# Counting an adjacency matrix: one register load per tile in place of one per sixteen tiles

### What does this kernel compute?

```python
# src, dst: (53125,), dst sorted ascending; x: (3125, 64); edge_attr: (53125, 32)
def _sage_layer(h, src, dst, W_self, W_neigh, b, n_nodes):      # layers 1, 2
    agg = jax.ops.segment_sum(h[src], dst, num_segments=n_nodes)
    deg = jax.ops.segment_sum(jnp.ones(...), dst, num_segments=n_nodes)
    return h @ W_self + (agg / jnp.maximum(deg, 1.0)) @ W_neigh + b
# layer 3: the same mean with W_l, W_r and relu
# layers 4 to 6: Tx1 = segment_sum(w[:, None] * x[row], col); x = norm(x @ W0.T + Tx1 @ W1.T + b)
# layers 7 to 11: msg = mlp(x)[src] * mlp(edge_attr); agg = segment_sum(msg, dst); x = layernorm(x + agg * res_w)
```

### What was edited?

The load of the sixteen places at the head of each round is taken out on both engines. In its place each of the sixteen tiles begins with a load of its own single place, ahead of that tile's waits.

```diff
                 def copy_counts(i):
 
                     ring = SLOTS * QUAD
-                    _, first = nc.values_load_multi_w_load_instructions(
-                        first_i[0:1, bass.ds(i * ring, ring)], engines=[act.engine], min_val=0, max_val=NODES - 1,
-                        bass_reorder=False,
-                        skip_runtime_bounds_check_because="the narrow program's tiles begin at real nodes")
                     for j in range(ring):
                         at = j % SLOTS * BANK
+                        _, first = nc.values_load_multi_w_load_instructions(
+                            first_i[0:1, bass.ds(i * ring + j, 1)], engines=[act.engine], min_val=0, max_val=NODES - 1,
+                            bass_reorder=False,
+                            skip_runtime_bounds_check_because="the narrow program's tiles begin at real nodes")
                         act.wait_ge(counted, i * ring + (j + 1))
                         wait(act, added, i * ring + j)
-                        nc.scalar.activation(adj[:, :, bass.ds(first[j], SPAN)],
+                        nc.scalar.activation(adj[:, :, bass.ds(first[0], SPAN)],
...
                 def count_edges(i):
 
                     ring = SLOTS * QUAD
-                    _, carry = nc.values_load_multi_w_load_instructions(
-                        carry_i[0:1, bass.ds(i * ring, ring)], engines=[pe.engine], min_val=0, max_val=NO_CARRY,
-                        bass_reorder=False, skip_runtime_bounds_check_because="it is a place in a ring of keys")
                     for j in range(ring):
+                        _, carry = nc.values_load_multi_w_load_instructions(
+                            carry_i[0:1, bass.ds(i * ring + j, 1)], engines=[pe.engine], min_val=0, max_val=NO_CARRY,
+                            bass_reorder=False, skip_runtime_bounds_check_because="it is a place in a ring of keys")
...
-                            of = both[:, bass.ds(carry[j], KEYS)].rearrange("p (c n) -> p c n", n=SPAN)[:, :, 0]
+                            of = both[:, bass.ds(carry[0], KEYS)].rearrange("p (c n) -> p c n", n=SPAN)[:, :, 0]
```

### Where does the old version spend its time?

How to read it: one execution, slowest core, us unless ns; L and a number is a source line. 1 busy time by engine, 2 the same in 40 slices (tenths; PEclk the granted TensorE clock), 3 DMA queues, 4 the chain that set the end, 5 groups by cost and what they waited for, 6 DMA issues and landing times.

```text
span 2599.9 us, 62392 instructions
## 1 busy us (share of the span) xinstructions
PE 2065.3 (79%) x23497; PEld 1666.0 (64%) x23498; DVE 1835.4 (71%) x2922; ACT 1117.4 (43%) x1936; POOL 1434.9 (55%) x1403
## 2 busy tenths in 40 slices
PE   2566658985788477777776899969997899969995
PEld 0233347985788356566654788848886788848884
DVE  8666668766432678888887777757776777767776
ACT  3666641011101233333333566646664566646663
POOL 1777775005775045554553477727774477727774
PEclk9999998987898689999998999979998899989997
DMA  6111111000110123232222243414442243414441
GB/s 226 21 25 24 21 25 24 1 0 13 27 26 13 40 79 96 87 96 88 93 90 86 80 130 130 136 38 135 135 130 95 83 135 128 133 48 131 131 132 55
DMA packets 229815, 207.04 MB, mean 80 GB/s; under 512 B 135891, under 2 KB 144339, under 8 KB 228539
## 3 DMA queue, kind: packets, MB, share of 16 engines
q1 hardware_dynamic: 216251, 196.33, 25.3%
q0 software_dynamic: 13312, 7.27, 1.3%
HBM read 151.39 MB, written 52.13 MB: 78 GB/s over the span
## 4 chain that ended last, share of the span: by engine, by line
PE 59%; DVE 20%; ACT 10%; issue 7%; ACTq 2%; POOL 2%; DVEq 0%; DMA 0%; SPq 0%; POOLq 0%
PE e_ps L1220 14%; PE agg_ps L1017 12%; PE agg_ps L1236 10%; PE agg_ps L1255 10%; PE z_ps L1212 8%; ACT adj L914 7%; DVE adj L1844 2%; DVE adj L1834 2%; DVE adj L1816 2%; DVE adj L1823 2%; PE e_ps L1127 1%; PE z_ps L1275 1%; DVE outs L1627 1%; ACT adj L868 1%; POOL adj L699 1%
## 5 line engine op out<-in xcount | busy, mean ns | idle before, releaser
L699 POOL TENSOR_TENSOR adj<-adj 128x512 f32<-128x512 f32 x410 | 449.4, 1096 | 393.2 <-ACT adj L854 378.6
L704 POOL TENSOR_TENSOR adj<-adj 128x512 bf16<-128x512 f32 x410 | 446.4, 1089 | 303.5 <-ACT adj L860 303.5
L670 POOL DMA_INDIRECT slots<-staged,slot_at x416 | 452.3, 1087 | 184.7 <-issue 130.5
L1220 PE MATMUL e_ps<-adj 128*128 128x128 f32 x3280 | 465.5, 286 | 24.8 <-DVE adj L1823 24.7
L854 ACT ACTIVATE adj<-adj 128x512 bf16<-128x512 f32 x410 | 258.3, 630 | 471.2 <-DVE adj L1816 471.2
L1807 DVE TENSOR_TENSOR adj<-e_ps,adj 128x512 f32<-128x512 f32 x410 | 283.5, 692 | 244.8 <-PE e_ps L1220 242.9
L1220 PEld LDWEIGHTS e_ps<-adj 128*128 128x128 f32 x3280 | 406.5, 195 | 68.8 <-DVE adj L1823 68.8
L1255 PEld LDWEIGHTS agg_ps<-adj 128*128 128x128 fp8e4 x3280 | 276.3, 101 | 203.2 <-issue 188.7
L1823 DVE SCALAR_TENSOR_TENSOR adj<-adj 128x512 f32<-128x512 f32 x410 | 368.8, 900 | 36.3 <-ACT adj L847 36.1
L1017 PE MATMUL agg_ps<-parts,adj 128*128 128x194 bf16 (+1 forms) x3750 | 338.9, 253 | 67.0 <-ACT parts L945 67.0
L1255 PE MATMUL agg_ps<-adj 128*128 128x192 bf16 x3280 | 362.5, 254 | 26.8 <-POOL adj L704 26.8
(11 more groups left out here) (236 smaller groups left out, 1842.9 us busy)
## 6 DMA issues: line engine op xcount, KB each, us to landing
adj<-turned_attr SPq DMA_DIRECT2D x164, 256.0 KB, 3.0
adj<-hot_sources SPq DMA_DIRECT2D x164, 256.0 KB, 3.5
adj<-hot_targets_in SPq DMA_DIRECT2D x164, 256.0 KB, 2.7
slots<-cat SPq DMA_DIRECT2D x8, 1394.0 KB, 17.8
adj<-slots SPq DMA_DIRECT2D x41, 272.0 KB, 3.2
turned_attr<-adj SPq DMA_DIRECT2D x41, 256.0 KB, 3.4
hot_sources<-adj SPq DMA_DIRECT2D x41, 256.0 KB, 2.0
hot_targets_in<-adj SPq DMA_DIRECT2D x41, 256.0 KB, 2.0
```

Of the source, the lines that this page charges most:

```text
L670: nc.gpsimd.indirect_dma_start(out=slots, out_offset=bass.IndirectOffsetOnAxis(ap=slot_at[:, t:t + 1], axis=0), in_=staged[:, k % 2, j, :] ...
L699: nc.gpsimd.tensor_tensor(rest_u[:, u % 2, :, :], msg_u[:, u % 2, :, :], parts_u[:, u % 3, :, 0, :], ALU.subtract).then_inc(rest_done, 1)
L704: nc.gpsimd.tensor_tensor(parts_u[:, u % 3, :, 2, :], rest_u[:, u % 2, :, :], parts_u[:, u % 3, :, 1, :], ALU.subtract).then_inc(low_done, 1)
L1220: last = nc.tensor.matmul(e_ps[:, n % 2, j * P:(j + 1) * P], act_u[:, n % 2, j * P:(j + 1) * P], WE2[:, l, :, :], start=True, stop=True)
```

### How fast was the old version?

| what | value |
|---|---|
| median of 3 runs | 2601.95 us (2601.78 to 2603.2) |
| profiled execution, its own time | 2601.66 us |
| span in the profile | 2599.9 us |
| PE busy, share of the span | 2065.3 us, 79% |
| DVE busy | 1835.4 us, 71% |
| ACT busy | 1117.4 us, 43% |
| POOL busy | 1434.9 us, 55% |
| share of the chain that ended last, copies at L914 | 7% |

### What did the forecast say?

ScalarE's copies bound the stage before, PE after: 0.32 + 0.49 + 0.2 is about 1.0 us per tile, times 416 gives 416 us against 279, +137 us. Forecast 2740 us, 8 times in 10 between 2690 and 2800.

### Faster or slower?

New time over old: 1.0265, so slower.

The kernel got slower: 2672.31 us median (2669.27 to 2674.58, 4 runs) against 2602.57 us; the ratio is 1.0265, with a 95% interval of 1.0247 to 1.0283. That is about 70 us; the prediction had 138 us.

What follows compares the result with a forecast made beforehand.

Steps and rivals of the forecast that it cites:

- ScalarE sets the pace before, with a head of about 1 us per round: Adjacency count before the change: ScalarE's copies set the pace, and a sixteen-register load of 1.02 us delays them once a round.
- Most of a load is a fixed latency, so a single one costs 0.49 us: Register loads on both engines: sixteen single ones cost about 7.8 us per round in place of 1.1.
- the prediction's own sum: PE tile in the adjacency count: 0.32 plus 0.49 plus some 0.2, about 1.0 us; times 416 against 279, +137 us.
- PE's other costs of about 0.2 us per tile: PE tile in the adjacency count: some 0.2 us for address, register work and gaps, beside 0.32 and the load.
- The load stops the sequencer: Each engine's sequencer works in order, and each single load stands ahead of its own tile's waits; 0.49 us per load.
- ScalarE's loads hide beside PE's: Adjacency count: ScalarE's load overlaps its copy, four banks let engines run side by side, and slower PE sets the pace.
- 0.86 us for ScalarE's tile: ScalarE tile after the change: 0.07 us issue, 0.05 address, 0.49 load, 0.25 to next copy; at this pace alone +80 us.
- Nearly all of it passes to the end: After the adjacency count: the next stage waits for the last copy, so nearly all of +137 us reaches the kernel's end.
- The way to a faster kernel, with all loads hidden and 26 us of round heads gone: Loads hide wholly under copies and matmuls, round heads go (26 x 1.0 us): about 2576 us; chance of faster 0.03.
- PE's 0.32 us per tile: PE in the adjacency count: the next tile follows 0.32 us after the first weight load, a term in PE's tile.

### Why the direction was right and the size was not

The main cause of the measured 70 us is PE's sequencer. In the changed kernel 415 of 416 tiles have a register load of 299 ns (median) on PE (the first tile has no carry), and the sequencer issues nothing while it runs. A PE tile that took 0.32 us when nothing held it up now takes 0.80, with the load and the register work beside it. So PE takes over the pace from ScalarE, and the stage that builds the adjacency matrix grows from 278.7 to 348.6 us. With PE's loads alone made single the kernel took 2669.7 us, as with the full change; with ScalarE's alone it took 2590.5 us, less than the 2601.1 us of the kernel before. Going through the prediction's steps:

- **ScalarE sets the pace before, with a head of about 1 us per round: right.** With ScalarE's loads made single and PE left alone, the stage fell by 11.7 us and the kernel by 10.5 us.
- **Most of a load is a fixed latency, so a single one costs 0.49 us: this is the step that failed.** Each tile does pay a fixed part again, so the sign was right, but the term for a single load in the PE tile was too large. The prediction took 0.49 us for it, from the only single loads in the trace, those of a flag near the kernel's start. The new loads take 299 ns on PE. The difference of 0.19 us, times 416, is 79 us. With 0.30 in place of 0.49, the prediction's own sum gives 0.82 us per tile, 341 us for the stage and +62 us in place of +137. The flag's load still takes 497 ns in the changed kernel, so it was no price for these. Why it is slower stays open; the early place in the kernel is not the reason, as one of the new loads on PE that started at 56.9 us, 3.7 us after the flag's, took 0.31 us. The reading behind the term fails too. A line through one register at 0.299 us and sixteen at 1.106 gives 0.054 us per register and 0.25 us fixed (an estimate from two points), so the fixed part is less than a quarter of the large load. Even the flag's 0.49 us gives 0.45 of 1.106. Sixteen single loads take 4.8 us a round, not 7.8, against 1.1 for the large one.
- **PE's other costs of about 0.2 us per tile: about right.** A tile in the loop is 0.80 us; less 0.32 and 0.30 that leaves 0.18, of which 0.05 is the address operation. In the unrolled first round, which has no such operation, early tiles took 0.50 us, less than 0.32 and 0.30 together, so the 0.32 must hold register work of the loop too, or a part of the load was hidden there; the runs do not say which.
- **The loop's end on PE: not costed.** It takes 1.29 us in place of 0.80, 25 times, 12 us. With tiles of 0.80 us (the sum above has 0.82) that brings the stage to about 345 of the 348.6 us measured; single loads of up to 0.47 us are among what is left.
- **The load stops the sequencer: right.** With each load moved one tile ahead of its use the kernel took 2670.3 us, no less than 2669.7. With a second load per tile it took 2834.0 us, 0.39 us more per tile.
- **ScalarE's loads hide beside PE's: right.** A ScalarE load starts 0.10 us after the copy before it is issued and ends before that copy does. The prediction's 0.86 us for ScalarE's tile came from the same mis-sized load; alone it takes 0.61 us.
- **Nearly all of it passes to the end: right.** The stage grew by 69.9 us and the span by 67.2.
- **The way to a faster kernel, with all loads hidden and 26 us of round heads gone: it held for ScalarE alone, and in part.** There 10.5 us came back; PE's own round head and 0.02 us more per tile took most of the rest. In the loop PE's tile grew by 0.48 us, more than the 0.30 of its load, and a second load added 0.39 us more, so the loads were not hidden there. That PE's 0.32 us per tile is itself mostly time of issuing fits these numbers and was not tested by itself.

A bound would have done better than the single figure. The sixteen-register load, at 1.106 us, bounds one register between 1.106 / 16 = 0.07 and 1.106 us, and 0.49 from another cell was one point in between. The range of 2690 to 2800 us was too narrow for that term: at 0.30 us per load the same sum gives 2664 us, outside the range.

On this price the Trainium skill has two figures. The page "DMA: Bandwidth & Descriptors", section "Latency and other measured facts", states a floor of about 600 ns for a `tensor_load`. The single loads here read SBUF and took 278 ns on ScalarE and 299 ns on PE at the median, 272 and 294 at the least, so the measurement decides against that floor for them. The page "Runtime: NRT & Kernel Launch", section "Instruction fetch mechanics", states about 200 ns per register for register loads even in bulk; the page's section "Terms" has these loads reading HBM. Here sixteen registers from SBUF took 1.02 to 1.11 us, 0.05 us for each beyond the first, and no run here loads registers from HBM.

### What carries over to other kernels?

A load of registers from SBUF costs the issuing sequencer a fixed part, here about 0.25 us by the estimate above, and about 0.05 us per register (0.30 us for one and 1.1 us for sixteen on PE). Sixteen in one load are cheaper than sixteen loads for the fixed part that they share. Loading one tile earlier did not hide it; a long instruction already issued did. So count loads per engine and set each against the work that the engine has queued at that point: beside a copy of 0.42 us a load was nearly free, beside 0.32 us of matmul issue it was paid in full. In a loop, add the register work around each load, here about 0.2 us. When a price comes from one unlike instance in the trace, let the range span the next nearest rows too.

### What did the runs show of the hardware?

TensorE's clock did not show in the time of this stage. In the profile of the kernel with ScalarE's loads alone made single, the granted clock was 0.50 (1.2 GHz) through the whole stage; in that of the kernel with PE's alone, 1.00 (2.4 GHz). The table of windows (window, length, busy us and count by engine, granted clock, DMA share, GB/s) of the first kernel:

```profile
75.00:343.00 268.00, 175.38 (x831) 86.43 (x831) 168.45 (x468) 184.49 (x416) 207.76 (x194) 0.50 0.18 25
```

and of the second:

```profile
75.00:425.00 350.00, 188.63 (x831) 86.42 (x831) 183.86 (x468) 184.52 (x416) 262.21 (x250) 1.00 0.19 25
```

The 128x300 matmul is recorded with a median of 410 ns in both; the profile models its end. These are two different kernels, but runs of one kernel agree too. Those of the first with a mean clock of 0.93 took 2590.0 and 2591.0 us, those with 0.86 took 2591.5 and 2588.7 us. The pace there is that of the copies and of issue, so a clock of half speed in these 268 us could not be seen in the time. The kernels in which PE's loads set the pace have no profile at the lower level in this stage.
